# Attention and MLP of a vision block in one software pipeline, with the MLP's stages in a new order

### Which function is being tuned?

```python
z = 1.0 / (einsum('bnhd,bhd->bnh', qh, kmean) + 1e-6)
out = einsum('bnhd,bhde->bnhe', qr, kv) * z[..., None]          # attention, query side
ta = out + dwconv3x3(v, lepe_w, lepe_b)
t = shortcut + ta * act_res @ outproj_w + outproj_b
t = t + dwconv3x3(t, cpe2_w, cpe2_b)                            # nine taps per channel
tn2 = layernorm(t, n2_g, n2_b)
mlp = gelu(tn2 @ fc1_w + fc1_b) @ fc2_w + fc2_b                 # 128 -> 512 -> 128
t = t + mlp
```

### What does the change do?

On every engine the list of attention and that of the MLP become two runs of `overlapped`, the MLP's starting at step 12, where attention has its last blocks under way. ScalarE's wait for all of attention's sums becomes a wait for the block that frees the tiles of the taps, ahead of the first centre term; TensorE's first variance product gets a wait for attention's last residual, since both use bank 6. In the MLP all lags are one less, and the order changes: VectorE does the norm's product first in its step; TensorE begins with the last down product, the first up product, the centre product; ScalarE has the square after the first GELU.

```diff
@@ -770,10 +770,8 @@
                     g.wait_ge(f2_lepe, done(i, b))
                     g.tensor_tensor(tile(2 + p), tile(2 + p), flat(2, b), ALU.mult).then_inc(f2_ta, 1)
 
-                pipelined(g, NB, [(3, ta), (1, turned)])
-
                 taps = [add_term("cpe2", tap) for tap in TERM_TAPS]
-                pipelined(g, NB, [(0, tap) for tap in taps])
+                overlapped(g, NB, [(0, [(3, ta), (1, turned)]), (NB, [(0, tap) for tap in taps])])
 
                 all_done(g, i, g_t)
                 clear_frame(signs())
@@ -1006,7 +1004,7 @@
                     a.activation(by_row(tile(4 + p)), prow(0, b), ACT.Identity, scale=tap_weight("lepe", TAPS[0]),
                                  bias=col("lepe_b")).then_inc(f2_centre, 1)
 
-                pipelined(a, NB, [(0, query_exp), (1, reciprocal), (1, lepe_centre)])
+                attention = [(0, query_exp), (1, reciprocal), (1, lepe_centre)]
 
                 def g_squares(b, p):
                     a.wait_ge(g_yc, done(i, b))
@@ -1031,10 +1029,18 @@
                     a.activation(signs()[:, ds(ROWS * b + 1, ROWS), 1:1 + S],
                                  flat(3, b).rearrange("p (r w) -> p r w", w=S), ACT.Sign).then_inc(g_sign, 1)
 
-                all_done(a, i, f2_lepe, f2_ta)
-                tap, first, second = terms("cpe2", 1, 0, f2_t2, g_t)
-                pipelined(a, NB, [(4, gelu(0)), tap, (6, sign), (4, gelu(1)), first, second, (4, gelu(2)), (3, g_root),
-                                  (4, gelu(3)), (2, g_squares)])
+                centre_tap, first, second = terms("cpe2", 1, 0, f2_t2, g_t)
+
+                def cpe2_centre(b, p):
+
+                    if is_first(b):
+                        a.wait_ge(f2_lepe, done(i, ((6 * BLK - 1) // SP - 1) // ROWS))
+                    centre_tap[1](b, p)
+
+                tap = (0, cpe2_centre)
+                mlp = [(3, gelu(0)), (2, g_squares), tap, (5, sign), (3, gelu(1)), first, second, (3, gelu(2)), (2, g_root),
+                       (3, gelu(3))]
+                overlapped(a, NB, [(0, attention), (NB, mlp)])
 
             a.wait_ge(borders, 1)
             pipelined(a, NB, [(3, silu_z(0)), (0, relus(0))])
@@ -1294,7 +1300,7 @@
                     pe.wait_ge(f2_t2, done(i, b - 1))
                     product(6, [(w_out, static(tile(2 + p)))]).then_inc(f2_out, 1)
 
-                pipelined(pe, NB, [(0, query), (1, denominator), (2, attend), (3, project), (2, convolve)])
+                attention = [(0, query), (1, denominator), (2, attend), (3, project), (2, convolve)]
 
                 def g_centre(b, p):
                     pe.wait_ge(g_t, done(i, b))
@@ -1302,6 +1308,8 @@
                     product(2, [(cen128, flat_rows(3, b))]).then_inc(g_yc, 1)
 
                 def g_variance(b, p):
+                    if is_first(b):
+                        pe.wait_ge(f2_t2, done(i, NB - 1))
                     pe.wait_ge(g_sq, done(i, b))
                     pe.wait_ge(g_log, done(i, b - 1))
                     product(6, [(avg128, static(tile(2 + p)))]).then_inc(g_var, 1)
@@ -1327,8 +1335,9 @@
                     return stage
 
 
-                pipelined(pe, NB, [(4, up(0)), (5, down(3)), (4, up(1)), (4, down(0)), (4, up(2)), (4, down(1)),
-                                   (3, g_variance), (4, up(3)), (4, down(2)), (2, g_centre)])
+                mlp = [(4, down(3)), (3, up(0)), (2, g_centre), (3, up(1)), (3, down(0)), (3, up(2)), (3, down(1)),
+                       (2, g_variance), (3, up(3)), (3, down(2))]
+                overlapped(pe, NB, [(0, attention), (NB, mlp)])
 
             pipelined(pe, NB, [(3, xz(0)), (0, l0(0))])
             with pe.Fori(0, B - 1, 1) as i:
@@ -1649,7 +1658,7 @@
 
                 left = side_tap("lepe", 0, 4, 1, f2_centre)
                 right = side_tap("lepe", 0, 4, 2, f2_centre)
-                pipelined(v, NB, [(2, left), (2, right), (0, query_phi), (1, weigh), (3, residual2), (2, add_taps)])
+                attention = [(2, left), (2, right), (0, query_phi), (1, weigh), (3, residual2), (2, add_taps)]
 
 
                 def tap_7(b, p):
@@ -1674,8 +1683,8 @@
                                            in1=halves(flat(3, b)), op0=ALU.add, op1=ALU.add).then_inc(g_x3, 1)
 
                 taps = [chain_tap(v, i, "cpe2", tap, 1, lambda p: chain_tile("cpe2", 2, p)) for tap in VECTOR_TAPS]
-                pipelined(v, NB, [(1, taps[0]), (1, taps[1]), (5, x3), (1, taps[2]), (1, taps[3]), (1, tap_7), (1, tap_8),
-                                  (3, g_normalise)])
+                mlp = [(3, g_normalise), (1, taps[0]), (1, taps[1]), (4, x3), (1, taps[2]), (1, taps[3]), (1, tap_7), (1, tap_8)]
+                overlapped(v, NB, [(0, attention), (NB, mlp)])
 
             begin(0, False)
             with v.Fori(0, B - 1, 1) as i:
```

### What did one profiled run look like?

How to read it: one execution, slowest core, us unless ns; L and a number is a source line. 1 busy time by engine, 2 the same in 40 slices (tenths; PEclk the granted TensorE clock), 3 DMA queues, 4 the chain that set the end, 5 groups by cost and what they waited for, 6 DMA issues and landing times. The chain is left out here.

```text
span 3733.8 us, 53627 instructions
## 1 busy us (share of the span) xinstructions
PE 2960.3 (79%) x17500; PEld 1598.4 (43%) x17500; DVE 2489.9 (67%) x2565; ACT 2368.8 (63%) x2681; POOL 1090.6 (29%) x612
## 2 busy tenths in 40 slices
PE   3678876969968877788996887776998688859699
PEld 2344334435534434434553433443554344344355
DVE  5687656875578656687466964768635896576771
ACT  2787545467678745447777864543867877454484
POOL 0235103632034500363103540146210453025530
PEclk9899997979989999898997999988999999988799
DMA  2001473600200157340020024743002004565101
GB/s 70 13 1 39 118 192 112 163 9 0 75 19 0 39 126 219 112 127 9 0 89 5 0 73 126 207 129 89 9 9 85 0 0 131 129 176 145 43 0 51
DMA packets 137195, 274.37 MB, mean 73 GB/s; under 512 B 17139, under 2 KB 93622, under 8 KB 137014
## 3 DMA queue, kind: packets, MB, share of 16 engines
q1 hardware_dynamic: 137014, 272.01, 26.4%
HBM read 194.07 MB, written 77.88 MB: 73 GB/s over the span
## 5 line engine op out<-in xcount | busy, mean ns | idle before, releaser
L1555 DVE SCALAR_TENSOR_TENSOR work<-region,cols,work 128x768 f32<-128x768 f32 x288 | 398.0, 1382 | 16.1 <-DVE work L1555 8.1
L738 POOL TENSOR_TENSOR region<-region 128x768 f32<-128x768 f32 x96 | 211.1, 2202 | 371.1 <-ACT region L919 365.4
L1075 PE MATMUL psum<-region,m_cen 128*128 128x384 f32 (+1 forms) x384 | 162.2, 548 | 171.3 <-DVE region L1669 62.3
L1075 PE MATMUL psum<-region,m_fc 128*128 128x384 f32 (+1 forms) x768 | 283.7, 493 | 10.1 <-ACT work L1026 10.1
L1323 PE MATMUL psum<-work,m_fc 128*128 128x384 f32 x768 | 282.6, 491 | 0.0
L702 POOL TENSOR_TENSOR work<-work 128x768 f32<-128x768 f32 x48 | 113.3, 2365 | 506.6 <-ACT work L839 424.5
L1473 DVE SCALAR_TENSOR_TENSOR work<-region,cols,work 128x768 f32<-128x768 f32 x144 | 202.3, 1430 | 78.7 <-POOL work L702 62.7
L1075 PE MATMUL psum<-work,m_avg 128*128 128x384 f32 x576 | 226.9, 519 | 15.1 <-ACT work L881 7.2
L277 DVE SCALAR_TENSOR_TENSOR region<-region,cols 128x768 f32<-128x768 f32 x192 | 223.9, 1166 | 19.7 <-POOL region L738 11.7
L714 POOL TENSOR_TENSOR work<-work,region 128x768 f32<-128x768 f32 x96 | 174.2, 1815 | 212.7 <-DVE work L1485 212.7
L1026 ACT ACTIVATE work<-psum,cols 128x768 f32<-128x768 f32 x192 | 173.1, 901 | 88.4 <-PE psum L1075 85.2
(11 more groups left out here) (234 smaller groups left out, 7554.5 us busy)
## 6 DMA issues: line engine op xcount, KB each, us to landing
work<-scratch_cpe SPq DMA_DIRECT2D x192, 196.0 KB, 4.1
work<-scratch_dwc SPq DMA_DIRECT2D x192, 196.0 KB, 4.1
work<-scratch_lepe SPq DMA_DIRECT2D x192, 196.0 KB, 3.9
region<-in_tab_ch SPq DMA_DIRECT2D x48, 768.0 KB, 5.2
region<-in_x SPq DMA_DIRECT2D x48, 384.0 KB, 3.3
region<-in_tab_tok SPq DMA_DIRECT2D x48, 384.0 KB, 3.2
out<-work SPq DMA_DIRECT2D x48, 384.0 KB, 2.4
scratch_cpe<-region SPq DMA_DIRECT2D x44, 392.0 KB, 4.5
```

The lines of the kernel that those rows point to most:

```text
L738: g.tensor_tensor(chain_tile(conv, n, p), chain_tile(conv, n - 1, p), chain_tile(conv, n, p), ALU.add).then_inc(tap_done[n], 1)
L1075: last = pe.matmul(psum[:, bank + s, 0:HC], weights[:, :], moving(s), start=(n == 0), stop=(n == len(terms) - 1))
L1555: v.scalar_tensor_tensor(out=by_row(tile(acc + p)), in0=prow(k, b, *TAPS[n]), scalar=tap_weight(conv, TAPS[n]), in1=by_row(tile(acc + p)), ...
```

### How fast was the old version?

| what | value |
|---|---|
| median of 3 runs (lowest to highest) | 3729.49 us (3726.65 to 3735.41) |
| profiled execution: time / span of its records | 3735.58 / 3733.8 us |
| busy: TensorE, VectorE, ScalarE, GpSimd | 79%, 67%, 63%, 29% of the span |
| first image, attention's query side, 626 to 737 us | TensorE busy 102.0 of 111 us |
| seam, 737 to 800 us | TensorE busy 30.7 of 63 us, granted clock 0.70 |
| MLP in its loop, 842 to 870 us | TensorE 26.7, ScalarE 24.0, VectorE 21.3 busy of 28 us, clock 1.00 |
| from one norm product on VectorE to the next there | 841.87 to 855.85: 14.0 us |

### What did the forecast say?

The prediction took the steady step as nearly TensorE's (ten products of 1.29 us, step 14.0); 17.5 us lost in the MLP less 16 won at the seam, times four images, gave +6 us: 3735 us, range 3703 to 3765.

### What happened to the run time?

The kernel now needs 0.84% more time.

The changed kernel takes 3758.93 us (median of 4 runs, 3755.02 to 3766.66), the kernel before in the same session 3730.66 us (3726.65 to 3735.41): ratio 1.0084, 95% interval 1.0066 to 1.0102. It is slower by 28 us.

The account below looks back on a forecast made before the run.

Parts of the forecast that it names:

- The gap after the last GELU: MLP steady step, TensorE: the product waiting for this GELU comes first, after a gap of 1.7 us instead of 0.7.
- The square between the first and second GELU: MLP steady step, ScalarE: the square waits for a late centre product; the third fc product waits some 1.1 us.
- A gap of 0.4 us at VectorE's last sum that should go: MLP steady step: a small wait of about 0.4 us at VectorE's last sum was to disappear.
- The cost of the order: MLP steps: about 1.7 us lost in each of eight, 1 us in three or four others, 17.5 us per image.
- The seam: Between attention and MLP: first fc product at 772.5 instead of 788.45, 16 us earlier per image.
- the early terms: Between attention and MLP, ScalarE: block 0's conv terms can start at about 736 instead of 751.69, without waiting for all attention.
- The sum: Whole kernel, four images: (17.5 - 16) x 4 = +6 us.
- The strongest way to the other side: MLP steps: square costs nothing, a step loses 0.7 us, 8 us per image; four images win 32 us: 3697 us.

### Why was the prediction right in direction and too small?

The main cause of the 28 us is the order of three stages in the MLP's step: with the last down product at the head of TensorE's step, the centre product behind the first up product, and the square behind the first GELU, a step takes 15.8 us instead of 14.0. With these three stages alone put back and everything else of the change kept, the kernel took 3685.0 us instead of 3758.9.

From an image's first query product to its MLP's last sum the kernel before takes 326.0 us and the changed kernel 331.3. The runs take the difference apart:

| kernel | us per image | difference |
|---|---|---|
| before | 326.0 | |
| terms and taps a block less ahead of the MLP, nothing else | 317.6 | -8.4 |
| joined with attention as well | 314.9 | -2.7 |
| the three stages in the new order as well: the changed kernel | 331.3 | +16.4 |

- **The gap after the last GELU: right.** The prediction had 1.7 us instead of 0.7 ahead of the first product behind that GELU. The product starts at 851.64 and the one before it at 848.68, so with 1.29 us per product the gap is 1.67 us; before, the same sum gives 0.82 (855.00 to 857.11). Before, the centre product, which does not need the GELU, ran in that time.
- **The square between the first and second GELU: right.** Forecast was a wait of 1.1 us for the third up product; by the starts of the products (856.90 and 859.22) it is 1.03 us, in seven steps of the first image. With only the down product moved behind the centre product this wait was gone and an image was 7.4 us shorter; with only centre and square put first it was 5.8 us shorter.
- **A gap of 0.4 us at VectorE's last sum that should go: wrong, and small.** Before the change, the down product that waits for this sum started 1.40 us after the product ahead of it (847.05 to 848.45), so there was 0.1 us to win. The three terms measure 0.85, 1.03 and 0.1, and make 1.8 us; the forecast's 1.0, 1.1 and 0.4 made 1.7.
- **The norm product at the head of VectorE's step: harmless in the steady step.** The prediction gave it no price. VectorE idles 6.5 us ahead of that product, and with the three stages put back and this product left at the head a step took 13.9 us.
- **The cost of the order: right in size.** The term was 17.5 us per image, eight steps at 1.7 us and three or four at 1 us. From the first norm product to the last sum an image takes 184.5 us instead of 167.6, which is 16.9 us. In the first image eight steps lost 1.5 to 2.1 us and three lost 1.2, while the first was 0.6 shorter.
- **The seam: the step that failed, in size and in cause.** The prediction gave 16 us per image, up to the first up product. The first up product of the first image came at 773.02 (forecast 772.5), and the mean gain to this product is 14.3 us. But 2.7 us of that is no gain. Before, a centre product stood between the first norm product and the first up product (785.75 to 788.45); now it stands behind the up product, and its time is spent in the MLP, where the prediction did not charge it. To the first norm product the gain is 11.6 us.
- **Where these 11.6 us come from.** The prediction gave all of its 16 us to the terms of block 0, which start at about 736 instead of 751.69 once attention and MLP are joined. They do start at 735.06. But with attention and MLP in two separate lists again, and ScalarE's wait for all of attention's sums back, 9.3 of the 11.6 us stayed; with the three stages put back in two lists as well 8.8 stayed, and that kernel ran in 3702.1 us against 3726.4 of the kernel before. The joining gives only the remaining 2.3 to 2.9. What gives the 8.8 is that terms and taps are one block less ahead of the MLP. With the first term at the same time, the Ln of the first block runs at 774.44 instead of 779.41, since ScalarE no longer has the terms of block 3 ahead of it. The norm product of that block runs at 776.25 instead of 784.66, since VectorE no longer has the taps of block 2 ahead of it either. The rows show both; no run has one without the other. That the forecast came near the 14.3 us was luck.
- **Why the early terms bring so little.** The taps that use them stand behind attention's last sum on VectorE, and this sum itself came later (753.85 instead of 748.69), since GpSimd did the terms ahead of attention's gate product.
- **A wrong reading of the diff behind it.** The description ahead of the prediction says that all lags of the MLP are one less. Terms, taps, centre product, square and norm product keep theirs; the root, variance, up, GELU, down, sum and sign stages have one less, and the norm product moves from the end of its step to the head. It is the distance from the taps to the MLP that shrank by a block, and the prediction did not price that.
- **The sum.** 16.9 - 11.6 is 5.3 us per image and 21.3 us in the traces, where the prediction had 1.5 and +6; the medians say 28. Most of what was missing is the seam's term. The forecast difference was smaller than either term could be off, so its sign was not secure; the chances given, 0.41 for slower and 0.37 for faster, said so.

The strongest way to the other side, that the square costs nothing and a step loses only 0.7 us, did not happen: the wait for the second GELU was there, 0.76 to 0.87 us, in the seven steps up to 906 us.

The Trainium skill (Perfetto Trace Analysis, Optimization Strategy) says that a kernel whose busiest engine changes over time may gain by interleaving those stretches. Here two pairs of kernels differ in the joining alone. By the traces it gives 10.3 and 10.7 us of 3,700. By the medians it gives 1 us with the order of the change, which is within the noise, and 17 us with the three stages put back, measured in two sessions. So the gain is small, and its size is not settled.

### What carries over to other kernels?

On an in-order engine the head of a step belongs to the stage whose input is already there, and a stage that waits for the longest chain of the step before (here variance, Ln, Exp, table load, GELU) goes behind it; for every product that another engine must answer before a later one can start, count the products in between, since each covers 1.29 us here. The depth of a software pipeline is paid once per run of it: where a run has only 12 blocks, one block less between two stages was worth more (8.4 us per image by the traces) than letting two runs overlap (2.7 us). A mark that the change itself moves in the order shifts time from one stretch to the next: here 2.7 us looked like a gain of the seam and a loss of the MLP. Test reorderings and joinings apart: here the joining, the shorter depth and the order came in one change, and the good part of it was hidden by the bad.

### What did the runs show of the hardware?

A switch of ScalarE's table costs little more than its load in these rows. In the changed kernel's steady step Exp starts at 864.33 and takes 0.84 us, the load starts at 865.19 and takes 1.28 us, and the GELU starts at 866.49:

```profile
864.33 0.84 ACT L1019 ACTIVATE work<-work 128x768 f32<-128x768 f32 x1
...
865.19 1.28 ACT L1024 ACT_TABLE_LOAD   x1
...
866.49 0.90 ACT L1024 ACTIVATE work<-psum,cols 128x768 f32<-128x768 f32 x1
```

From the end of Exp to the start of the GELU that is 1.32 us. The Trainium skill (ScalarE: Activation LUTs, What ACT_TABLE_LOAD costs) gives 1.283 us for the load, with which the trace agrees, and a drain of 1.38 us with it, 2.66 us for a switch; the rows leave no room for that drain, and the measurement decides. Two switches per step are 2.6 us of ScalarE's time, and one of them lies in the chain from the variance product to the last GELU.

The granted clock in the stretch from 737 to 800 us rose with the change: 0.86 of full speed instead of 0.70, with TensorE busy 42.8 us of the 63 instead of 30.7. Before, the clock was 1.00 from 737 to 750 us, with TensorE busy 9.9 of 13 us; from 750 to 762 us TensorE was busy 1.7 of 12, and from 762 to 787 us the clock was 0.50, the lower of its two levels (1.2 GHz), with TensorE busy 7.1 of 25. In the changed kernel it was 0.79 from 762 to 787 us, a mean of both levels, with TensorE busy 18.4 of 25.
